# Fewer warming matmuls, weight loads moved between two issuing engines, and a reordered opening of attention in a macaron block

## What was changed

The warming shrinks from 20 calls and 4 calls to 11. VectorE measures the first half of group 0 before it centres the gate. The loads of w2 are issued by SyncE, ahead of the experts, and no longer by ScalarE between the copies of the groups. The loads of the w1 ring for the experts 4 to 15 are issued by ScalarE, and wait for the first product of the expert whose buffer they take. The counting of group 2 stands ahead of the first table matmuls. One of the three writes of the second side of batch 0 is issued by SyncE. The idle-time matmuls ahead of the first maxima fall from 102 to 73, and the transposes, projections and values of batch 1 stand behind or between the maxima, one place later each.

```diff
-        def load_w1(sp, n):
+        def load_w1(eng, n):
             k = n % UNROLL
             if n >= UNROLL:
-                sp.wait_ge(w1_used, n - UNROLL + 1)
-            sp.dma_start(w1_ring[:, k, :], w1[n % EXPERTS]).then_inc(w1_loaded[k], 16)
+                eng.wait_ge(hidden_placed, 2 * (n - UNROLL + 1))
+            eng.dma_start(w1_ring[:, k, :], w1[n % EXPERTS]).then_inc(w1_loaded[k], 16)
...
-                    if s == 0 and c == 0:
-                        i.then_inc(w1_used, 1)
...
                 if n + 1 < last:
                     rectify(act, n + 1, (n + 1) % UNROLL)
+                if layer == 0 and n + UNROLL < last:
+                    load_w1(act, n + UNROLL)
                 if n + 2 < last:
                     keep_slots_turned(act, n + 2, (n + 2) % UNROLL)
...
+        def write_slot(eng, n, c, part, slot):
+
+            eng.wait_ge((first_part_ready, parts_ready)[part], n * 2 + (c + 1))
+            eng.dma_start(qk_rows[n % ROW_BUFFERS, :, :, slot, :, c, :].rearrange("g h d t -> (g h) d t"),
+                          parts[:, c, part, :]).then_inc(parts_written[c], 16)
...
             for n in range(UNROLL):
                 load_w1(sp, n)
+            for c in range(EXPERTS // UNROLL):
+                load_w2(sp, c)
             for n in range(EXPERTS):
-                if n + UNROLL < EXPERTS:
-                    load_w1(sp, n + UNROLL)
                 write_y(sp, n)
...
             write_parts(sp, 0, 0)
+            write_slot(sp, 0, 1, 0, 2)
             load_side(sp, 0, 0)
...
+            measure_piece(dve, 0, 0)
             dve.wait_ge(gate_loaded, 16 * len(gate_constants))
             centre_gate(dve)
-            for piece in range(3):
-                measure_piece(dve, 0, piece)
+            measure_piece(dve, 0, 1)
+            measure_piece(dve, 0, 2)
...
                 keep_group(act, g)
-                load_w2(act, g)
...
-            write_parts(act, 0, 1)
+            write_slot(act, 0, 1, 0, 0)
+            write_slot(act, 0, 1, 1, 1)
             load_side(act, 0, 1)
...
-            warm_array(pe, 20)
+            warm_array(pe, 11)
             pe.wait_ge(gate_loaded, 16 * len(gate_constants))
             average_gate(pe)
-            warm_array(pe, 4)
             turn_group(pe, 0)
...
             keep_array_busy(pe, 14, 0)
+            count_group(pe, 2)
             add_to_table(pe, 0)
-            count_group(pe, 2)
...
-            keep_array_busy(pe, 102, 0)
+            keep_array_busy(pe, 73, 0)
             pe.wait_ge(ring_cleared, 2)
             pe.wait_ge(prep_kept, kept_before(1))
             pe.wait_ge(sides_rotated, 4)
-            prep_turn(pe, 1)
             for q in range(2):
                 for j in range(UNITS):
                     max_pair(pe, q, j)
-                    if (q, j) in ((0, 2), (0, 3), (0, 4), (0, 5)):
-                        project(pe, 1, j - 2)
-                    if (q, j) == (0, 6):
+                    if (q, j) == (0, 2):
+                        prep_turn(pe, 1)
+                    if (q, j) in ((0, 3), (0, 4), (0, 5), (0, 6)):
+                        project(pe, 1, j - 3)
+                    if (q, j) == (0, 7):
                         project_v(pe, 1)
```

More of the change, by code:

```diff
@@ L229, in macaron_block_kernel @@
         w1_loaded = [sem(f"w1_loaded{k}") for k in range(UNROLL)]
-        w1_used = sem("w1_used")
         slots_loaded = [sem(f"slots_loaded{k}") for k in range(UNROLL)]
```

## The computation

```python
x = x + 0.5 * ffn(layernorm(x), Wg, w1, w2)
x = x + attn(layernorm(x), wq, bq, wk, bk, wv, bv)   # 16 heads of 8, softmax over 512 keys
x = x + 0.5 * ffn(layernorm(x), Wg, w1, w2)

def ffn(x, Wg, w1, w2):            # 4096 tokens, 16 experts, hidden 512
    gate = softmax(x @ Wg)
    idx = argmax(gate)             # one expert for each token
    loc = place of the token among the tokens of its expert
    h = relu(einsum("ecm,emf->ecf", dispatched, w1))   # at most 256 tokens for an expert
    out = einsum("ecf,efm->ecm", h, w2)
    return out[idx, loc] * gate[idx] * (loc < 256)
```

## Where the time went without the edit

| | before |
|---|---|
| median of 3 runs (lowest, highest) | 595.88 us (594.49, 598.13) |
| profiled execution, its own time | 595.71 us |
| span of that execution in the profile | 593.9 us |
| mean granted TensorE clock | 0.985 |
| busy: TensorE, VectorE, ScalarE, GpSimd | 91%, 73%, 62%, 62% |
| DMA, mean over the span | 92 GB/s |
| loads of x: from issue to landing, median | 5.4 us |
| ScalarE's wait ahead of the copies of the turned slots (L956) | 43.7 us in 32 |

### Its profile

One profiled execution on the slowest core, in us unless ns is written; L12 is line 12 of the kernel. 1 busy time (PEld: TensorE's weight loads), 2 busy tenths in 40 slices (PEclk: granted clock), 3 DMA queues, 4 the chain that ended last, 5 costly groups with the idle time before them and its releaser, 6 DMA issues.

```text
span 593.9 us, 13325 instructions
## 1 busy us (share of the span) xinstructions
PE 543.1 (91%) x5046; PEld 299.8 (50%) x5046; DVE 436.1 (73%) x941; ACT 367.4 (62%) x524; POOL 367.5 (62%) x576
## 2 busy tenths in 40 slices
PE   9889979999989999999999999999999999999995
PEld 8769878965322323332322332322323232789995
DVE  4844545386988888988988988988999991236663
ACT  2623333112378788888888888888888889134442
POOL 1166768838765685787788788666642604227775
PEclk9889999999899999999999999999999999999998
DMA  9814554122225042042042142131231200125541
GB/s 266 243 36 112 168 183 143 46 80 81 63 87 193 20 131 63 24 133 79 28 131 72 36 132 73 52 100 66 55 100 49 55 20 23 35 65 139 146 128 33
DMA packets 50754, 54.77 MB, mean 92 GB/s; under 512 B 7462, under 2 KB 35903, under 8 KB 50690
## 3 DMA queue, kind: packets, MB, share of 16 engines
q1 hardware_dynamic: 41932, 38.45, 22.3%
q0 software_dynamic: 4096, 8.18, 4.8%
q10 hardware_dynamic: 4662, 7.29, 4.1%
HBM read 32.84 MB, written 18.15 MB: 86 GB/s over the span
## 4 chain that ended last, share of the span: by engine, by line
PE 51%; ACT 16%; POOL 6%; issue 6%; DVE 3%; DMA 0%; POOLq 0%; ACTq 0%; DVEq 0%
ACT probs L1670 15%; PE psum L1684 13%; PE psum L1661 7%; PE psum L1594 6%; PE psum L947 6%; PE psum L927 5%; PE psum L371 4%; DVE neg_max L1607 3%; PE psum L1446 3%; POOL prep_xn L1404 2%; POOL prep_y L1195 1%; PE psum L1462 1%; PE psum L1699 1%; POOL prep_rstd L1396 1%; PE psum L907 1%
## 5 line engine op out<-in xcount | busy, mean ns | idle before, releaser
L1607 DVE TENSOR_REDUCE neg_max<-psum 128x2 f32<-128x1024 f32 x256 | 303.4, 1220 | 34.9 <-PE psum L1594 31.6
L1670 ACT ACTIVATE probs<-psum 128x1024 f32<-128x1024 f32 x256 | 256.8, 1022 | 58.7 <-PE psum L1661 56.1
L1684 PE MATMUL psum<-probs,v_ring 128*32 128x256 f32 x2048 | 164.5, 392 | 5.3 <-issue 3.3
L1594 PE MATMUL psum<-qk_ring 24*128 24x512 f16 x512 | 99.0, 386 | 17.7 <-ACT probs L1670 13.5
L1661 PE MATMUL psum<-qk_ring 26*128 26x512 f16 x512 | 99.8, 386 | 1.3 <-DVE neg_max L1607 0.6
L1661 PEld LDWEIGHTS psum<-qk_ring 26*128 26x128 f16 x512 | 24.1, 91 | 107.8 <-issue 68.9
L1684 PEld LDWEIGHTS psum<-probs,v_ring 128*32 128x32 f32 x2048 | 41.7, 108 | 57.8 <-issue 47.1
L947 PE MATMUL psum<-w_sb,hidden 128*128 128x128 f32 x512 | 66.8, 275 | 0.0
L947 PEld LDWEIGHTS psum<-w_sb,hidden 128*128 128x128 f32 x512 | 64.4, 192 | 1.7
L927 PE MATMUL psum<-slot_xn_t,w_ring 128*128 128x256 f32 x256 | 63.5, 392 | 0.9 <-ACT slot_xn_t L956 0.9
L371 PE MATMUL psum<-counters 128*128 128x256 bf16 x491 | 58.1, 275 | 0.0
(11 more groups left out here) (196 smaller groups left out, 583.7 us busy)
## 6 DMA issues: line engine op xcount, KB each, us to landing
w_ring<-w SPq DMA_DIRECT2D x32, 256.0 KB, 2.9
qk_ring<-qk_rows SPq DMA_DIRECT2D x31, 256.0 KB, 2.6
qk_rows<-parts SPq DMA_DIRECT2D x45, 128.0 KB
proj<-proj SPq DMA_DIRECT2D x24, 128.0 KB, 2.1
slots<-stage ACTq DMA_DIRECT2D x4, 584.0 KB, 3.0
slot_rows<-slots SPq DMA_DIRECT2D x16, 146.0 KB, 2.3
probs<-x SPq DMA_DIRECT2D x8, 256.0 KB, 5.4
y_rows<-new_rows SPq DMA_DIRECT2D x16, 128.0 KB, 2.4
```

Source lines behind the costliest of these rows:

```text
L1594: i = nc.tensor.matmul(psum[:, ring_bank(("max", q, j)) + pair, :], qk_ring[rows, g, 0, tile * P:(tile + 1) * P], qk_ring[rows, g, 1, :], ...
L1607: nc.vector.tensor_reduce(neg_max[:, q % 2, 2 * par:2 * par + 2, tile], psum[:, bank:bank + 2, :], AX.X, ALU.max, negate=True).then_inc(ma ...
L1670: nc.scalar.activation(probs[:, tile, par::2, :], psum[:, bank:bank + 2, :], ACT.Exp, scale=SCALE).then_inc(scores_used, 1)
L1684: i = nc.tensor.matmul(psum[32 * head:32 * head + 32, BENCH["weighed", pair], columns], v_ring[:, q % QUADS, tile, head, :], probs[:, tile ...
```

## Forecast, written ahead of the run

Two starts, the opening and attention, where one engine's next step waits for a single late event, were taken as the bound. 5.0 and 1.8 make 6.8 us off 595.9, with 0.4 kept back: 589.5 us, range 586.5 to 593.5.

## Timing with the edit

Change in run time: -0.84%.

| | before | after |
|---|---|---|
| median (lowest, highest), 18 runs each on one chip | 595.04 us (593.86, 598.13) | 590.50 us (588.12, 594.76) |
| ratio of after to before, 95% interval | | 0.9916 (0.9896 to 0.9935) |
| profiled execution, its own time | 595.71 us | 589.24 us |
| its span | 593.9 us | 587.3 us |
| its mean granted TensorE clock | 0.985 | 0.991 |

The change makes the kernel faster by 0.65% to 1.04%. The forecast was 589.5 us with a range of 586.5 to 593.5, so the time lies inside the range. The forecast gave 0.53 to "faster by over 1%" and 0.43 to "within 1%"; the measured 0.84% is the second, the less likely of the two by the forecast, though the interval reaches just over 1%.

A forecast was written before the change was run, and what follows sets the result against it.

The forecast's parts named there:

- kept back 0.4 for the second weights: First experts: 0.4 us held back because the transfers of the second weights now end nearer to the first gathers.
- Shorter warming: Opening: eleven warming calls end near 5 us instead of about 8.0, putting the logits 3.1 us earlier.
- The feared way to 597 us: Opening: less warming leaves TensorE at the lower clock, doubling some 8 us of work; gathers meet late weights; 597 us.
- Second weights off ScalarE and the counting ahead of the table: Opening: with the weights on SyncE and counting first, VectorE's waits of 1.59 and 0.29 us go; 1.9 us.
- The first maxima: Start of attention: maxima begin sooner without batch 1's transposes in front and with split writes; sum 1.8 us.
- moving the transposes of batch 1 from the front: Start of attention: the maxima start behind these transposes; taking them away from the front gives 1.1 us.
- splitting three writes over two engines: Start of attention: three writes took ScalarE 1.91 us to issue; splitting them gives perhaps 0.7 us more.
- The ring on ScalarE: Experts: the ring's loads cost about 0.4 us of issue each inside ScalarE's idle 1.37 us per expert; counted zero.

The follow-up runs named there:

- the whole attention part: Kernel before with 73 idle-time matmuls, the new order among the maxima and one write on SyncE; 593.11 us against 595.70, ratio 0.9954.
- the opening part alone: Kernel before with shorter warming, earlier first measurement, second weights on SyncE and counting ahead of the table; 597.69 us against 595.70, ratio 1.003.

## Review

### Why the prediction was right, and where its terms were off

The main cause of the measured outcome is that two starts of the program, each waiting for one late event, were moved ahead: the first expert's, because the table of places is ready 4.3 us sooner (27.4 us in place of 31.7), and attention's, because its first maxima no longer wait behind idle-time matmuls (14.5 us behind the last normalised input in place of 17.8). The kernel takes 590.5 us in place of 595.0 (0.9916, 0.9896 to 0.9935), which is 5.0 us. The prediction summed 6.8 us and kept back 0.4 for the second weights, which were to end nearer to the first gathers; from the table to the first turned slot it took 6.6 us before and takes 6.7 after, so that cost was nearly nothing.

- **Shorter warming, put at 3.1 us: right, with one step off.** With the old warming put back into the changed kernel the table was read 3.2 us later, and the ratio to before went from 0.9916 to 0.9952, 2.1 us with intervals that just overlap. The prediction let the eleven calls run at the mean rate of the twenty and end near 5 us; they ended at 6.10, because the first matmuls follow one another every 0.21 us and only later ones every 0.11. The feared way to 597 us, a lower clock through transposes, logits and counting, did not come: the 32 matmuls of the first logits took 3.76 us, as before (3.75). It is real all the same. With 54 warming matmuls of 52 columns in place of the 22 of 128 they took 6.93 us (the row of the granted clock reads 1.00 there, so it is the pace that tells), the table came 11.5 us later, and the kernel took 601.2 us (1.008).
- **Second weights off ScalarE and the counting ahead of the table, put at 1.9 us: too large.** It measured 1.1 us at the table. The step that failed was to add two idle times of VectorE, 1.59 and 0.29 us, as if nothing stood behind them. They did go. But then VectorE's own places and marks set the pace: ScalarE idles 2.52 us for places and TensorE 1.24 us for marks. So the opening brought 4.3 us and not 5.0.
- **The first maxima, put at 1.8 us: the sum near by luck, its pieces wrong.** The prediction gave 1.1 us to moving the transposes of batch 1 from the front, and 0.7 us to splitting three writes over two engines. One number alone, 73 idle-time matmuls in place of 102, measured 0.994 in the kernel before (0.992 to 0.9959), as much as the whole attention part with 0.9954 (0.9938 to 0.9969). The split is worth 0.1 us (3.87 us from write to load with it, 3.99 without), and all writes put back on ScalarE cost nothing that can be measured (0.9911). The prediction took the idle matmuls to fit, because in the one trace it read they ended with the landing of the first quad. In that trace the load that follows the three writes went out late, 5.95 us behind the first of them, with an instruction load between; in the eleven traces without one at that place it is 3.80 to 4.08 us. In those the matmuls end well behind the landing, and 3.3 us could be had. Of these, 0.9 us are given back ahead of the first exponential, by the transposes and projections that now stand among the maxima, and by the last maximum 1.6 us are left on the mean of the traces, part of which may be the clock.
- **The ring on ScalarE, put at zero: right, or slightly too kind.** Alone it measured 1.0016 (1.0000 to 1.0032); put back in the changed kernel, 0.991 beside 0.9916.
- **Not foreseen: the parts do not add up.** By the ratios, the opening part alone made the kernel 1.8 us slower (1.003), the attention part alone 2.7 us faster, the ring alone 1.0 us slower; together they are 5.0 us faster. With the opening part alone, an instruction load of 16 KB fell among the last packets of the last scatter of the second routing, one packet was late, and the load of the slots went out 2.0 us later; behind that wait the second experts began at the lower clock and took 1.6 us more. Thirteen useless matmuls, put where TensorE waits anyway, moved the load, and the ratio fell from 1.003 to 0.9953 (597.7 and 593.0 us). The load still met the scatter there, earlier among its packets, and the wait shrank by 0.9 us only; with the full clock behind it that makes 2.4 of the 4.6 us between the ratios, and the rest isn't shown. In the full change the load starts 7.1 us behind the scatter and costs nothing. The prediction did not look at this, so here it was lucky.

What stays open: the traced pair differs by 6.6 us of span, the medians by 4.5. Some of that is the first expert, at half the clock in the trace of before and at the full clock in that of after (5.33 and 2.76 us for the same twelve matmuls); a kernel with the same instructions up to there as before had the full clock, so it doesn't come from the change. Whether the change makes that fall rarer isn't settled. Nor is why three of the changed kernel's 18 runs took 594.2 to 594.8 us; there is no trace of one of them. In the trace at hand all 22 warming matmuls ran at the slow pace of 0.21 us and the faster one came just behind them, so that it comes later in some executions is a possibility that no run tested. Of the loss with the opening alone, the trace explains 3.6 us, and the rest is open; those runs had a lower mean granted clock (0.978) than those with the thirteen matmuls (0.986), and among the runs of one and the same kernel the time rises by 1.8 us for each 0.01 less of it (one straight line through all runs, each kernel's mean taken out).

### What to carry to other kernels

Before an idle time is counted as gain, ask what ends next behind it: here the two idle times of VectorE went whole, and the table gained only 1.1 of 1.9 us. Matmuls that are there only to fill a wait have to be sized by the moment at which the awaited data lands in an undisturbed trace, not in the one at hand; taking 29 of them away brought as much as the whole attention part. Warming can be shortened by its count, which took 3.2 us off the opening here, but narrower matmuls left TensorE at half pace behind it in the one trace of them, so read the durations of the work behind the warming and not its length alone. If a part tried alone comes out worse than the sum of its rows says, compare where the instruction loads fall beside transfers that someone waits for, and move them with a few idle matmuls before the idea is given up.

### What the runs showed of the hardware

- Instruction loads use the DMA engines and can hold up a transfer that they meet. The profile has 40 loads of 16 KB in the changed kernel. In four traces in which one started 0.75 to 1.69 us behind the last scatter of the second routing, the next step went out 1.1 to 2.0 us later than in the ten others (3.38 to 4.30 us, 2.29 to 2.33 us), each time 2.6 us behind the start of that load. Three loads at 1.92 to 1.98 us, behind the scatter's last packet at 1.86, cost nothing. Beside three writes of attention, three traces with a load 2.92 to 3.23 us behind the first show 5.01 to 5.95 us, the eleven others 3.80 to 4.08 us. The Trainium skill calls the crossing of such a block mostly hidden ("Runtime: NRT & Kernel Launch", section "Instruction fetch mechanics"). The 16 KB agree; what a crossing costs the engine itself no run here measures, but what the loads do to other transfers is not hidden.
- TensorE starts at half pace, and the row of the granted clock doesn't show it. Warming matmuls of 128 columns in 32-bit floats, each with a load of 128 x 128 weights, follow one another every 0.21 us at first; in before, from the 24th on, every 0.11 us. With 54 matmuls of 52 columns it stayed at 0.21 us for 11.8 us, and the transposes and logits behind them took 3.65 and 6.93 us in place of 1.91 and 3.75, at a granted clock of 1.00 in the profile's rows.
- The granted clock differs between executions of the same instructions: 0.50 to 0.53 in the first expert of one, 1.00 in another, worth up to 3.4 us by the end of the experts. In one kernel with eight more idle matmuls ahead of it, the wait was 1.09 us in place of 1.83 and the clock behind it 1.00 in place of 0.59; five runs of that kernel lie within 1.2 us.
